# First MLP block of a decoder layer prepared beside the last eight scan steps, and the scan's last tile projected between the first gate and up products

**Profile.** The page is one execution under the profiler, slowest core; times in us unless marked ns, Lnnn a source line. Parts: engine busy times, 40 slices in busy tenths (PEclk is TensorE's granted clock), DMA queues, the critical chain, the costliest instruction groups (busy, mean ns, idle before and its releaser), DMA issues.

```text
span 548.1 us, 9468 instructions
## 1 busy us (share of the span) xinstructions
PE 506.8 (92%) x3160; PEld 438.5 (80%) x3160; DVE 373.4 (68%) x764; ACT 298.7 (54%) x666; POOL 216.0 (39%) x233
## 2 busy tenths in 40 slices
PE   6989899699999986999999996999999899999994
PEld 5878788478778865897989885999899789898983
DVE  4739864689999998467663779788886354646333
ACT  4877467678778767535341755657556241414130
POOL 1442022788778856326152352000800042425250
PEclk9889999999999995999999998999999999999997
DMA  8100330200000006000000000000000000101011
GB/s 308 62 2 2 39 62 1 106 1 1 0 0 0 0 0 270 0 1 1 1 1 1 1 2 0 1 1 1 1 1 1 1 1 1 39 1 38 2 38 40
DMA packets 12319, 14.12 MB, mean 26 GB/s; under 512 B 5498, under 2 KB 10362, under 8 KB 12026
## 3 DMA queue, kind: packets, MB, share of 16 engines
q1 hardware_dynamic: 12282, 13.64, 8.0%
HBM read 10.74 MB, written 2.26 MB: 24 GB/s over the span
## 4 chain that ended last, share of the span: by engine, by line
PE 76%; DVE 12%; ACT 5%; issue 3%; POOL 2%; DMA 1%; SPq 0%; DVEq 0%; POOLq 0%; ACTq 0%
PE psum L1572 55%; PE psum L1912 6%; PE psum L1784 5%; PE psum L1899 2%; DVE q_pairs L1454 2%; DVE work L1210 2%; DMA wide<-in_win 1%; PE psum L1742 1%; PE psum L1613 1%; DVE stream L1384 1%; DVE late L1477 1%; PE psum L1798 1%; POOL act_low L745 1%; PE psum L1600 1%; DVE late L1398 1%
## 5 line engine op out<-in xcount | busy, mean ns | idle before, releaser
L745 POOL TENSOR_TENSOR act_low<-late,act_high 128x512 fp32r<-128x512 f32 x44 | 56.9, 1292 | 72.4 <-ACT act_high L1021 72.4
L1013 ACT ACTIVATE late<-psum 128x512 f32<-128x512 f32 (+1 forms) x48 | 28.6, 596 | 82.4 <-PE psum L1572 82.4
L1398 DVE TENSOR_TENSOR late<-late,psum 128x512 f32<-128x512 f32 x44 | 30.0, 685 | 43.7 <-PE psum L1572 41.0
L1210 DVE SCALAR_TENSOR_TENSOR work<-psum,vec,work 128x509 f32<-128x509 f32 (+2 forms) x72 | 48.2, 737 | 0.0
L1021 ACT CAST act_high<-late 128x512 fp32r<-128x512 f32 (+1 forms) x48 | 29.5, 614 | 31.3 <-PE psum L1572 23.9
L1369 DVE TENSOR_TENSOR late<-psum,stream 128x256 f32<-128x256 f32 x32 | 13.3, 422 | 40.1 <-PE psum L1572 33.4
L1099 ACT ACTIVATE prob<-prob 128x616 f32<-128x616 f32 x32 | 23.0, 718 | 32.4 <-DVE prob L1481 32.4
L1912 PEld LDWEIGHTS psum<-values,probT 128*128 128x128 f32 (+1 forms) x320 | 37.0, 191 | 3.5 <-ACT probT L1092 3.5
L558 POOL TENSOR_SCALAR block_in_rstd<-cross_mean_var 128x4 f32<-128x4 f32 x4 | 0.8, 193 | 97.1 <-DVE cross_mean_var L1515 96.9
L1912 PE MATMUL psum<-values,probT 128*128 128x51 f32 (+2 forms) x320 | 38.5, 277 | 0.5 <-ACT probT L1092 0.5
L1572 PE MATMUL psum<-hT_high,ffn_gu_high 128*128 128x512 f32 x96 | 37.9, 394 | 0.5 <-DVE stream L1505 0.5
(11 more groups left out here) (230 smaller groups left out, 1578.1 us busy)
## 6 DMA issues: line engine op xcount, KB each, us to landing
stream<-in_x SPq DMA_DIRECT2D x4, 512.0 KB, 9.3
out<-late SPq DMA_DIRECT2D x4, 512.0 KB, 2.9
ffn_gu<-in_ffn_gu SPq DMA_DIRECT2D x1, 1536.0 KB, 9.2
mlp_gu<-in_mlp_gu SPq DMA_DIRECT2D x1, 1408.0 KB, 5.9
wide<-in_win SPq DMA_DIRECT2D x1, 768.0 KB, 7.1
mlp_down<-in_mlp_down SPq DMA_DIRECT2D x1, 768.0 KB, 5.6
ffn_down<-in_ffn_down SPq DMA_DIRECT2D x1, 768.0 KB, 10.7
keys<-keys SPq DMA_DIRECT2D x4, 154.0 KB
```

The source lines that it names most:

```text
L745: nc.gpsimd.tensor_tensor(act_low[:, m, :], act[:, m % 2, :], act_high[:, m, :].bitcast(f32), ALU.subtract).then_inc(p.act_ready, 1)
L1013: nc.scalar.activation(silu_gate[0:rows, m % 2, :], bank(2 + 2 * (m % 2))[0:rows], ACT.Silu) \
L1210: nc.vector.scalar_tensor_tensor(conv[:, m + u, shift:], psum[:, at + 512 * u:at + 512 * u + BLOCK - shift], conv_w[:, conv_place[m + u], ...
L1398: nc.vector.tensor_tensor(act[:, m % 2, :], silu_gate[:, m % 2, :], bank(3 + 2 * (m % 2)), ALU.mult) \
```

**Starting point.**

| | before |
| --- | --- |
| time, median of 3 runs | 547.82 us (547.38 to 552.02) |
| profiled execution | 549.85 us, span 548.1 us |
| busy: TensorE, VectorE, ScalarE, GpSimd | 506.8, 373.4, 298.7, 216.0 us |
| share of TensorE in the chain that ended last | 76% |
| VectorE: state update of one step (8 x 128x64); remainder of a 128x512 piece of the weights; split of a 128x512 half of the block | 1.61, 0.70, 0.69 us |
| GpSimd: one reciprocal root of 128x4 (two instructions), late in the scan | 0.52 and 1.03 us |
| TensorE: last tile's transposes and projection, at the lower clock | 0.66 and 2.9 us |

**Computes.**

```python
# x: (2, 1024, 256); every matrix product and sum in float32
def mixer(u):                         # Mamba2, 8 heads of 64, state 128
    z, xBC, dt = split(u @ in_proj.T)
    x, B, C = split(silu(causal_conv4(xBC) + conv_b))
    dt = softplus(dt + dt_bias); dA = exp(dt * -exp(A_log))
    for t in range(1024):             # h: (heads, 64, 128)
        h = h * dA[t] + dt[t] * outer(x[t], B[t]); y[t] = h @ C[t]
    y = rmsnorm((y + D * x) * silu(z), ssm_norm_w)
    return y @ out_proj.T

def attn(x):
    h = x + mixer(rmsnorm(x, norm_w))
    g = rmsnorm(h, post_norm_w)
    return h + (silu(g @ gate_w.T) * (g @ up_w.T)) @ down_w.T   # 688 hidden

x = layernorm(x + attn(x))
x = layernorm(x + cross_attention(x, ctx))     # 16 heads, 77 context rows
x = layernorm(x + ffn(x))                      # 768 hidden, int weights / 127
```

**Change tried.**

- The hardware loops of the scan end four chunks earlier, and the last eight steps are unrolled on every engine. After a step's own work each engine then does a piece for block 0: GpSimd the gated tiles' reciprocal roots (step 8), the block's (step 12) and the sum into the stream (13); VectorE the sums `hs` (9, 10), the low part of the first split of gate and up weights (12, 15) and of the transposed block (13, 14); ScalarE the high part of the weights (9, 15), the squares (10, 11), the scaling (12, into room of `zs` that is no longer read) and the drains of the transposed block (13, 14); TensorE the transposes into bank 2 (13, 14).
- Step 15 leaves out its update of the state, which nobody reads.
- The last tile's transposes come after the gate and up products of m = 0, its projection after those of m = 1. On ScalarE and VectorE the work for it, for the gates of m = 0 and 1 and for block 1's sum is put in the matching order.
- The reciprocal roots of the tiles of block 1 are computed apart from those of blocks 2 and 3, and the split of `mlp_down` comes behind the first gates of block 0.

```diff
         wout = wide[:, at_win - INNER // P * DIM:at_win].rearrange("p (k n) -> p k n", n=DIM)
+        first_normed = zs[:, 1:1 + BLOCK_TILES * DIM // INNER, :].rearrange("p t (u d) -> p (t u) d", d=DIM)
+
         scan = ExitStack()
...
             pool.wait_ge(z_filled, TILES)
-            for c in steps(pool, 0, CHUNKS):
+            def beside_step(n):
+
+                if not isinstance(n, int):
+                    return
+                if n == 8:
+                    first = slice(0, BLOCK_TILES)
+                    pool.wait_ge(gated_squared, 7)
+                    rstd(gated_rstd[:, first], gated_ss[:, first], 1.0 / INNER, RMS_EPS, gated_rstd_ready)
+                if n == 12:
+                    mlp_in_rstd(0)
+                if n == 13:
+                    pool.wait_ge(mlp.in_step, BLOCK_TILES)
+                    first = slice(0, BLOCK_TILES)
+                    nc.gpsimd.tensor_tensor(stream[:, first, :], stream[:, first, :], hs[:, :, :], ALU.add) \
+                        .then_inc(mlp.in_step, 1)
+
+            for c in steps(pool, 0, CHUNKS, last=4):
                 for b in range(BATCH):
...
                     else:
                         if isinstance(n, int) and n == 1:
                             pool.wait_ge(t_filled, 6 * BLOCKS)
-                        weigh_state(n - 1, 1 - b, last[1])
+                        if not (isinstance(n, int) and n == TILES - 1):
+                            weigh_state(n - 1, 1 - b, last[1])
                         add_skip(n - 1)
                         pool.wait_ge(y_skipped, n)
                     nc.gpsimd.tensor_tensor(xd, xtok[:, tile, :].rearrange("p (h e) -> p h e", h=SSM_HEADS), skip, ALU.mult) \
                         .then_inc(xd_ready, 1)
-
-            first = slice(0, BLOCK_TILES)
-            pool.wait_ge(gated_squared, step_of(BLOCK_TILES - 1, 0)[0] + 1)
-            rstd(gated_rstd[:, first], gated_ss[:, first], 1.0 / INNER, RMS_EPS, gated_rstd_ready)
+                    beside_step(n)
+
             add_skip(TILES - 1)
-            mlp_in_rstd(0)
-            pool.wait_ge(gated_squared, TILES)
-            rest = slice(BLOCK_TILES, TILES)
-            rstd(gated_rstd[:, rest], gated_ss[:, rest], 1.0 / INNER, RMS_EPS, gated_rstd_ready)
+            for tiles, steps_done in ((slice(BLOCK_TILES, 2 * BLOCK_TILES), TILES - 1), (slice(2 * BLOCK_TILES, TILES), TILES)):
+                pool.wait_ge(gated_squared, steps_done)
+                rstd(gated_rstd[:, tiles], gated_ss[:, tiles], 1.0 / INNER, RMS_EPS, gated_rstd_ready)
             def out_rstd(p, i):
...
                 mlp_remainder(i, 1)
+                if i == 0:
+                    remainder(mlp.down_high_ready, mlp.down_low_ready, mlp_down_low, mlp_down, mlp_down_high)
                 if i == 1:
...
                 need(act_e, gated_squared, n)
-                nc.scalar.activation(bank(2), gated, ACT.Square, accum_out=gated_ss[:, bass.ds(tile, 1)]) \
+                squares_to = zs[:, 0, :] if isinstance(n, int) and n >= 8 else bank(2)
+                nc.scalar.activation(squares_to, gated, ACT.Square, accum_out=gated_ss[:, bass.ds(tile, 1)]) \
                     .then_inc(gated_squared, 1)
...
             act_e.wait_ge(kv_filled, BATCH * KD + BATCH)
-            for c in steps(act_e, 0, CHUNKS, last=1):
+
+            def square_hs(i, which=range(BLOCK_TILES)):
+
+                for t in which:
+                    act_e.wait_ge(mlp.in_step, 5 * i + t + 1)
+                    need(act_e, mlp.in_rstd, i)
+                    need(act_e, mlp.in_squared, BLOCK_TILES * i + t)
+                    nc.scalar.activation(square_junk_late, hs[:, t, :], ACT.Square, accum_out=block_ss[:, t:t + 1]) \
+                        .then_inc(mlp.in_squared, 1)
+
+            def fold_high(k, which=range(KD)):
+
+                for u in which:
+                    nc.scalar.activation(mlp_gu_high[:, u, mlp_splits[k]], mlp_gu[:, u, mlp_splits[k]], ACT.Copy,
+                                         scale=vec[:, VEC["post_w"]][:, u:u + 1]).then_inc(mlp.high_ready, 1)
+
+            def drain_first(k):
+
+                act_e.wait_ge(mlp.hT_filled, k + 1)
+                nc.scalar.copy(hT_high[0][:, k, :], bank(2)).then_inc(mlp.hT_ready, 1)
+
+            def beside_step(n):
+
+                if not isinstance(n, int):
+                    return
+                if n == 9:
+                    act_e.wait_ge(mlp_gu_loaded, 16)
+                    act_e.wait_ge(xd_ready, 9)
+                    fold_high(0, (0,))
+                if n == 10:
+                    square_hs(0, (0, 1))
+                if n == 11:
+                    square_hs(0, (2, 3))
+                if n == 12:
+                    act_e.wait_ge(mlp.in_rstd, 1)
+                    for t in range(BLOCK_TILES):
+                        normed = nc.scalar.activation(first_normed[:, t, :], hs[:, t, :], ACT.Copy,
+                                                      scale=block_in_rstd[:, t:t + 1])
+                    normed.then_inc(mlp.hs_ready, 1)
+                if n == 13:
+                    drain_first(0)
+                if n == 14:
+                    drain_first(1)
+                if n == 15:
+                    fold_high(0, (1,)), fold_high(1)
+
+            for c in steps(act_e, 0, CHUNKS, last=4):
                 for b in range(BATCH):
...
                             nc.scalar.copy(cb_step[:, 1 - b], cb[:, following[1]]).then_inc(cb_copied, 1)
+                        beside_step(n)
                     if isinstance(n, int) and n == 0:
                         weigh_following()
                     else:
                         finish_step(n - 1, last[1], weigh_following)
-
-            def square_hs(i):
-
-                for t in range(BLOCK_TILES):
-                    act_e.wait_ge(mlp.in_step, 5 * i + t + 1)
-                    need(act_e, mlp.in_rstd, i)
-                    need(act_e, mlp.in_squared, BLOCK_TILES * i + t)
-                    nc.scalar.activation(square_junk_late, hs[:, t, :], ACT.Square, accum_out=block_ss[:, t:t + 1]) \
-                        .then_inc(mlp.in_squared, 1)
-
-            def fold_high(columns):
-
-                for k in range(KD):
-                    nc.scalar.activation(mlp_gu_high[:, k, columns], mlp_gu[:, k, columns], ACT.Copy,
-                                         scale=vec[:, VEC["post_w"]][:, k:k + 1]).then_inc(mlp.high_ready, 1)
-
-
-            act_e.wait_ge(xd_ready, TILES)
-            act_e.wait_ge(xdt_ready, TILES)
-            square_hs(0)
-            act_e.wait_ge(mlp_gu_loaded, 16)
-            fold_high(mlp_splits[0])
-
-            def split_rest():
-                for columns in mlp_splits[1:]:
-                    fold_high(columns)
-
-            finish_step(TILES - 1, TILES - 1, split_rest)
             def gates(p, i, m, full, rest):
...
                 drain_high(query_hT_filled, query_hT_ready, hT_high[i % 2], i, query_hT_bank(i))
-            act_e.wait_ge(mlp_down_loaded, 16)
-            nc.scalar.copy(mlp_down_high, mlp_down).then_inc(mlp.down_high_ready, 1)
-            drain_high(mlp.hT_filled, mlp.hT_ready, hT_high[0], 0)
+            mlp_gates(0, 0)
+            finish_step(TILES - 1, TILES - 1, lambda: (fold_high(2), act_e.wait_ge(y_skipped, TILES), mlp_gates(0, 1), square_hs(1)))
             for i in range(BLOCKS):
-                mlp_gates(i, 0)
-                if i < BLOCKS - 1:
-                    square_hs(i + 1)
-                mlp_gates(i, 1), mlp_main(i, 0), mlp_gates(i, 2), mlp_main(i, 1)
+                if i:
+                    mlp_gates(i, 0)
+                    if i < BLOCKS - 1:
+                        square_hs(i + 1)
+                    mlp_gates(i, 1)
+                mlp_main(i, 0), mlp_gates(i, 2), mlp_main(i, 1)
+                if i == 0:
+                    act_e.wait_ge(mlp_down_loaded, 16)
+                    nc.scalar.copy(mlp_down_high, mlp_down).then_inc(mlp.down_high_ready, 1)
                 if i == 1:
...
             dve.wait_ge(log_decay_ready, 1)
-            for c in steps(dve, 0, CHUNKS):
+            def split_first_low(k):
+
+                dve.wait_ge(mlp.hT_ready, k + 1)
+                nc.vector.tensor_tensor(hT_low[0][:, k, :], bank(2), hT_high[0][:, k, :].bitcast(f32), ALU.subtract) \
+                    .then_inc(mlp.hT_split, 1)
+
+            def fold_low(k, which=range(KD)):
+
+                for u in which:
+                    dve.wait_ge(mlp.high_ready, KD * k + u + 1)
+                    nc.vector.scalar_tensor_tensor(
+                        mlp_gu_low[:, u, mlp_splits[k]], mlp_gu[:, u, mlp_splits[k]], vec[:, VEC["post_w"]][:, u:u + 1],
+                        mlp_gu_high[:, u, mlp_splits[k]].bitcast(f32), ALU.mult, ALU.subtract).then_inc(mlp.low_ready, 1)
+
+            def add_mixer(i, which=range(BLOCK_TILES)):
+
+                for t in which:
+                    tile = BLOCK_TILES * i + t
```

(96 more changed lines are left out.)

**Forecast.** TensorE was taken to set the scan's pace, VectorE a close second, with a 12.0 us TensorE hole behind. 547.8 - 10.1 (hole) - 3.0 (clock) + 3.5 (scan cost) = 538.2 us, range 534.5 to 541.5 us.

**After the run.** New time over old: 0.9899, so faster.

| | before | after |
| --- | --- | --- |
| time, median of 12 runs each, taken in turns | 549.74 us (547.38 to 552.95) | 543.97 us (541.17 to 548.25) |
| ratio | | 0.9899, interval 0.9871 to 0.9927 |
| span of the profiled execution | 548.1 us | 541.3 us |

The kernel is faster by 1.0%, 5.5 us with an interval of about 4.0 to 7.1 us. 9.6 us were forecast. The median of before over these 12 runs is also 1.9 us higher than that of the 3 runs that the forecast started from.

A forecast was written before the change was run, and what follows sets the result against it.

The forecast's parts named there:

- The gap and the clock: Between scan and first gate product: 10.1 us of TensorE's 12.0 us hole go; full clock gives back 3.0 us.
- The cost in the scan: Last eight scan steps: block 0's preparation beside them costs 3.5 us on VectorE, GpSimd and TensorE together.
- The free time: VectorE in the scan: some 0.4 us free in each of six steps, against about 4.5 us of added work.
- the forecast's own pieces: Scan: VectorE about 4.5 us added, 1.6 us returned by the dropped state update; GpSimd's delays; TensorE's transposes 0.9 us.
- The lateness from GpSimd: Scan: two rsqrt chains and a 1,024-wide sum can make skip addition and gating 1 to 2 us late in three steps.
- Nothing is lost in the stage behind: Stage after the scan: it runs on TensorE's products alone, so what is gained there stays.
- The absolute number: Whole kernel: 538.2 us forecast from a base of 547.8 us, with chance 0.93 for faster by over 1%.

**Why the prediction was wrong.**

The changed kernel is faster by 5.5 us where 9.6 us were forecast, with 538.2 us forecast and 543.97 us measured. The main cause of what was measured: the gap of TensorE between the scan and the first gate product is gone, with the half-speed products behind it, and from the last scan step to the second block's transposes the kernel takes 17.59 us instead of 30.74. Of these 13.15 us the scan takes back 5.86 and the stretch behind 0.91. What remains is 6.4 us in the traces and 5.5 us (1.0%) in the ratio of the times. Below, a step of the scan is measured from its transposes of the gated tile to the next step's.

- **The gap and the clock: right, in mechanism and size.** The forecast took 10.1 us for the gap and 3.0 us for products at the lower clock, 13.1 us; measured are 13.15. The last tile's transposes and projection, which the forecast left in with 1.9 us, take 0.35 and 1.41 us in the trace after (before, the transposes still ran at clock 1.00 and only the projection at 0.50). The first 48 gate and up products took 13.94 us before and 11.20 after. Before, the granted clock was 0.50 in 210 to 215 us; after, it is 1.00, with TensorE busy all 5 us. The weight transfer at 369 GB/s in the same window did not take TensorE's time or clock there.
- **The weave: no term of its own in the forecast.** Weave is here the placing of the last tile's transposes and projection between the first gate and up products; the forecast has its effect inside the 10.1 us, as if nothing waited. With the weave alone undone, this stretch took 20.83 us, 3.2 us more, and the whole kernel 548.89 us, not to be told from before (ratio 0.9988, interval 0.9962 to 1.0014). The clock stayed at 1.00 there, so the weave is not what keeps it up. By the traces the preparation without the weave leaves 2.3 us of the gain after what the scan takes back, which the times don't confirm, and the weave adds 3.2 us and, behind it, 0.8. The weave without the preparation was not run.
- **The cost in the scan: the step that failed.** The forecast put it at 3.5 us, from VectorE's free time of some 0.4 us a step, rsqrt chains and a sum on GpSimd, and 0.9 us of transposes. It was 5.86 us. The free time was about right: VectorE was busy 46.1 of the 50 us from 150 to 200 us before, 0.47 us free a step. Unrolling had no part in it: with unrolling alone the steps stayed at 6.0 us and the ratio was 0.9999.
  - The two steps with the residual sums took 3.1 us of it (7.58 us each, not 6.0). The forecast charged a pair of sums 0.83 us, half of the 1.66 us that four of them took in the gap, where GpSimd rested. In the scan a pair took 1.67 us, because VectorE's instruction with two SBUF inputs stood until GpSimd's instruction beside it had ended; and so pushed back, the gating product ran into the next one (1.19 us, 0.69 without).
  - When the sums read one input from PSUM, at the same width and place, the pair took 0.87 us, the gating product 0.69, the two steps 6.30 and 6.29 us instead of 7.58, and the kernel 540.03 us. With the sums cut to 32 of 256 columns the steps still took 7.43 and 7.47 us: not their width cost the time, but their meeting GpSimd. So 2.6 us of the 5.86 were this collision, and without it the term is 3.3 us, near the forecast's 3.5.
  - That nearness is in part luck, as the 3.5 us are no sum of the forecast's own pieces. Taken one behind the other, these are 4.5 - 6 x 0.4 - 1.6 + 0.9 = 1.4 us, and 1 to 2 us in each of three steps for GpSimd: 4.4 to 7.4 us. The lateness from GpSimd was put too high for the rsqrt chains: the steps that hold them grew by 0.1 us (step 8) and 0.4 us (step 12). For the sum into the stream (2.81 us) it was about right: that step grew by 1.5 us to 7.52 and fell to 6.68 with the sum cut to 32 columns. The last step grew by 0.7 us. Apart from the collision and this sum, no run separates what these steps cost.
- **The sign was in the trace before.** Four sums of the same form took 1.66 us at 202.84 us and 2.91 us at 215.35 us, where GpSimd worked on `mlp_down` (213.34 to 216.79 us): the 1.44 us to GpSimd's end, and then about what four sums take. The forecast read only the cheap ones. The dear ones in VectorE's timeline before, and GpSimd's instruction beside them:

```profile
215.35 2.91 DVE L1322 SCALAR_TENSOR_TENSOR hs<-mixed,gated_rstd,stream 128x256 f32<-128x256 f32 x4
```

```profile
213.34 3.45 POOL L740 TENSOR_TENSOR mlp_down_low<-mlp_down,mlp_down_high 128x1536 fp32r<-128x1536 f32 x1 [1.39 <-ACT mlp_down_high L1039]
```

- **Nothing is lost in the stage behind: wrong by 0.9 us.** The forecast had that stage run on TensorE's products alone. The split of `mlp_down`, 3.5 us, now stands on GpSimd between block 0's remainders, the low parts of its gated hidden tiles (`act_low`). VectorE waits 2.57 us for one of them, and TensorE stands 0.71 us in the chain. The timelines of GpSimd and VectorE after:

```profile
220.69 3.50 POOL L756 TENSOR_TENSOR mlp_down_low<-mlp_down,mlp_down_high 128x1536 fp32r<-128x1536 f32 x1
```

```profile
225.54 0.69 DVE L1466 TENSOR_TENSOR late<-late,psum 128x512 f32<-128x512 f32 x1 [2.57 <-POOL act_low L761]
```

  No run moved this split, so it is read from the trace, not shown by an experiment.
- **The absolute number.** With the base of twelve runs the same terms would have given 540.1 us, so the base alone does not explain the miss. The 5.8 us between 538.2 and 543.97 us are 1.9 us of the base (547.82 us of three runs, 549.74 of twelve), 2.4 us of the scan, 0.9 us of the stretch behind, and 0.6 us that the medians differ from the traces, well inside their interval.

The Trainium skill, SBUF — State Buffer, "Who interferes with whom", says that VectorE shares its second pair of SBUF ports with GpSimd and that this pair is an exclusive lock. By the same section of the Trainium skill, a VectorE instruction with two SBUF inputs contends with a GpSimd instruction that reads SBUF. One with at most one SBUF input, outside the two-port modes, does not, says the Trainium skill there. This case agrees: 1.67 us a pair with two SBUF inputs, 0.87 us with one, and a 32-column sum that stood 0.93 us until GpSimd's product ended.

**What to carry to other kernels.**

Work moved beside a loop is not to be priced by its duration in a quiet stretch, but by what its engine shares with the others there: for VectorE, look at whether both inputs lie in SBUF and what GpSimd does at that moment, and search the trace for the same instruction in company. When a loop is paced by one engine and a second one is busy 90% of the time, a delay of the second passes into the step but for the little that it has free: a pair of sums of 0.87 us made the step 0.3 us longer, a pair of 1.67 us with a gating product 0.5 us longer made it 1.6 us longer. And a gap that costs the clock is worth its own length plus half of the slow stretch behind it. Early preparation without the reordering closed most of it (9.9 of 13.15 us), but with the last dependent tile left in its old order the kernel's time was not to be told from before (548.89 us, ratio 0.9988).

**What the runs showed of the hardware that was not expected.**

- The width of a blocked instruction mattered little: sums of 256 and of 32 columns took 1.67 and 1.30 us a pair beside GpSimd's product of 1.38 and 1.08 us.
- The blocking goes both ways: in the kernel whose sums read one input from PSUM, VectorE's gating product came first (166.48 us), and GpSimd's select, started at 166.63 us, took 1.54 us instead of 1.15. In the changed kernel a pair of sums and GpSimd's product started 0.01 us apart and both were long, 1.67 us (0.87 alone) and 1.38 us (1.05 beside the sums with one SBUF input).
- A pause within the scan can lower the clock: with the sums ahead of the decay products TensorE stood 1.35 us and was busy 1.66 of the 3 us from 161 to 164 us, then busy throughout, and from 166 to 170 us had a granted clock of 0.51 and 0.64 (1.2 GHz for most of it). The changed kernel's own pauses of 1.32 us in two successive steps left the clock at 1.00, and so did those of 1.4 us each around the last tile without the weave. What sets the cases apart no run shows.
